# Layer 1's last unit closed partly on TensorE and GpSimd, one latent product moved, and another order of the feed-forward's down products

### What does this kernel compute?

```python
# layer 1 attention, per sequence: 16 heads, 100 queries, 1444 keys
q_big  = rope(einsum(q_hk, w_kc_q));  kv_r = rope(kv_c)
scores = einsum(q_big @ W_qr, kv_r @ W_kr)
attn   = softmax(scores)                       # over the 1444 keys
ctx    = einsum(attn, kv_r) @ w_kc_kv
x      = x + tanh(g_xattn[1]) * (ctx @ Wo.T)
# feed-forward of either layer: 32 (layer 0) or 16 (layer 1) experts and 2 shared tiles
hidden = silu(h @ gate) * (h @ up)             # for every expert
x      = x + tanh(g_ffn) * sum_e weight[token, e] * (hidden_e @ down_e)
```

### Which lines change?

- The last unit's last tile of keys (36 rows) is no longer added by VectorE: TensorE adds it to the total by a second pair of products with ones. The last times_kv comes after the total, and the last batch of them is split (two at slot 93, one at slot 96).
- ScalarE copies that unit's product out of PSUM, and GpSimd instead of VectorE multiplies it by the reciprocals, in four chunks.
- The blank products of "keep_awake" between the last projection's chunks go away; five instead of four come ahead of it.
- The eighth latent product moves from behind the part after the first unit's turn_shift to right ahead of that turn_shift; with it move the ScalarE casts that follow it, which now come ahead of keep_shift.
- In both feed-forwards one down product instead of two follows the 16th and 17th tile, and two from the 18th on; the rest is caught up later.
- In layer 0's feed-forward one spread of the routing weights instead of two goes ahead of the ring's loads, and one more behind each of the first three loads, where it was one behind the third and one behind the sixth.

```diff
--- before.py
+++ after.py
@@ -799,8 +799,9 @@
     SLOTS, SLOT0 = 6, 2
     HIDDEN, SILUS = LAG + 2, 3
     WEIGH_AHEAD = 3
-    WIDE, LOADS_PER_SPREAD, SPREAD_FIRST = 8, 3, 2
+    WIDE, LOADS_PER_SPREAD = 8, 1
     RING = k.weights.RING
+    SPREAD_FIRST = 1 if ALL > RING else n_exp // WIDE
     finished, k.used = k.used, []
 
     with ExitStack() as st:
@@ -897,7 +898,7 @@
 
         def downs_until(n):
 
-            return max(0, min(2 * (n + 1 - LAG), n + 1 - CLOSE))
+            return max(0, min(n + 1 - LAG + max(0, n - LAG - 1), n + 1 - CLOSE))
 
         def downs_with(n):
             return range(downs_until(n - 1), downs_until(n))
@@ -1003,7 +1004,7 @@
         ahead += ([("latent", g - 1)] if g else []) + now[2 * third:]
     left = [("part", i) for i in range(sum(parts_with), AHEAD_PARTS)]
     of_unit_0 = first_part[1] - sum(parts_with)
-    between = {0: [("vo", 2)], 1: [("turn_shift", 0), ("keep_shift", 0)], 2: [("latent", 7)], 3: [("vo", 3)], 4: [("awake", 2)]}
+    between = {0: [("vo", 2)], 1: [("latent", 7), ("turn_shift", 0), ("keep_shift", 0)], 3: [("vo", 3)], 4: [("awake", 2)]}
     ahead += left[:of_unit_0] + [("largest", 0)]
     for n, step in enumerate(left[of_unit_0:]):
         ahead += [step] + between.get(n, [])
@@ -1027,15 +1028,17 @@
         by_slot[at + 2] += [("turn_shift", u), ("keep_shift", u)]
     INVERT_AT, CHUNKS = 9, 4
     PROJECT_AT = (SLOTS + 15, 15, 15, 3)
-    for j in range(NSLOT // 2):
+    for j in range(NSLOT // 2 - 1):
         by_slot[2 * j + 2].append(("sum", j))
+    kv_after = {s: range((s - 1 - BATCH) // 2, (s - 1) // 2) for s in range(BATCH + 1, NSLOT - BATCH + 2, BATCH)}
+    kv_after |= {NSLOT - 3: range(NSLOT // 2 - 4, NSLOT // 2 - 2), NSLOT: (NSLOT // 2 - 2,)}
     for u in range(UNITS):
         last = u == UNITS - 1
         by_slot[SLOTS * (u + 1) + (2 if last else INVERT_AT)].append(("den", u))
         for n in range(CHUNKS):
             at = SLOTS * (u + 1) + (2 if last else INVERT_AT + n * 0)
             by_slot[at].append(("invert", CHUNKS * u + n))
-            if last or n == CHUNKS - 1:
+            if not last and n == CHUNKS - 1:
                 by_slot[at].append(("keep", u * CHUNKS + n))
         by_slot[SLOTS * (u + 1) + PROJECT_AT[u]].append(("project", u))
         if u % 2:
@@ -1071,7 +1074,8 @@
         part_done, part_max, nm_set, sturn, skept, shift_in = (
             sem(n) for n in ("part", "part_max", "nm", "sturn", "skept", "shift_in"))
         summed, summed_p, den_done, inverted, kept_ones = (sem(n) for n in ("summed", "summed_p", "den", "inverted", "kept_ones"))
-        scored, exped, pair, cc_ready, proj, added = (sem(n) for n in ("scored", "exped", "pair", "cc_ready", "proj", "added"))
+        scored, exped, pair, cc_ready, proj, added, kv_copied = (
+            sem(n) for n in ("scored", "exped", "pair", "cc_ready", "proj", "added", "kv_copied"))
         norm, normed = layer_norm(k, 2, st, bank0=6)
         next_norm, _ = layer_norm(k, 3, st, bank0=0)
 
@@ -1265,14 +1269,22 @@
 
         def total_of(pe, u):
 
-            pe.wait_ge(summed, (NKT - 1) * (u + 1))
+            last_unit = u == UNITS - 1
+            pe.wait_ge(summed, (NKT - 1) * (u + 1) - last_unit)
             if u < UNITS - 1:
                 pe.wait_ge(summed_p, (NKT - 1) * (u + 1))
             pe.wait_ge(kept_ones, 1)
             ring_free(pe, ("den", u))
             for up in range(2):
-                last = nc.tensor.matmul(P[64 * up:64 * up + 64, ring_bank["den", u], 0:CH], ones[:], acc[u % 2][:, up, :], start=True, stop=True)
+                last = nc.tensor.matmul(P[64 * up:64 * up + 64, ring_bank["den", u], 0:CH], ones[:], acc[u % 2][:, up, :], start=True, stop=not last_unit)
+            if last_unit:
+                pe.wait_ge(exped, NSLOT)
+                for up in range(2):
+                    last = nc.tensor.matmul(P[64 * up:64 * up + 64, ring_bank["den", u], 0:CH], ones[0:KREST, :],
+                                            pt[(NSLOT // 2 - 1) % PT][0:KREST, up, :], start=False, stop=True)
             last.then_inc(den_done, 1)
+            if last_unit:
+                times_kv(pe, NSLOT // 2 - 1)
 
         def project(pe, u):
 
@@ -1287,8 +1299,6 @@
                     pe.wait_ge(cc_ready, UNITS + h % 4)
                 last = nc.tensor.matmul(P[0:SQ, PROJ_BANK[b], 0:D], cc[b][:, h // 4, (h % 4) * SQ:(h % 4 + 1) * SQ], v1[:, h, :],
                                         start=(h == 0), stop=(h == NH // 2 - 1))
-                if u == UNITS - 1 and h % 4 < 3:
-                    k.keep_awake(AWAKE_BANK, 1)
             if u % 2:
                 last.then_inc(proj, 1)
 
@@ -1307,12 +1317,11 @@
                     scores_by_key(pe, s)
                 for what, i in steps:
                     if (what, i) == ("project", UNITS - 1):
-                        k.keep_awake(AWAKE_BANK, 4)
+                        k.keep_awake(AWAKE_BANK, 5)
                     if what in turn:
                         turn[what](pe, i)
-                if s % BATCH == 1 and BATCH < s < NSLOT + BATCH:
-                    for j in range((s - 1 - BATCH) // 2, (s - 1) // 2):
-                        times_kv(pe, j)
+                for j in kv_after.get(s, ()):
+                    times_kv(pe, j)
             k.keep_awake(AWAKE_BANK, 8)
             next_norm.tensor(pe)
             k.keep_awake(AWAKE_BANK, 3)
@@ -1378,6 +1387,8 @@
                 for what, i in (by_slot[s - 1] if s else []):
                     if what in turn:
                         turn[what](act, i)
+            act.wait_ge(pair, NSLOT // 2)
+            nc.scalar.copy(acc[0][:, 0, :], P[:, 6 + (UNITS - 1) % 2, 0:CH]).then_inc(kv_copied, 1)
             next_norm.scalar_std(act)
             next_norm.scalar_keep(act)
 
@@ -1480,6 +1491,12 @@
                                                 ).then_inc(added_halves, 1)
             for j in range((UNITS - 1) * NKT):
                 add_probs(pool, nc.gpsimd.tensor_tensor, j, slice(1, 2), summed_p)
+            pool.wait_ge(kv_copied, 1)
+            pool.wait_ge(cc_ready, UNITS - 1)
+            for n in range(CHUNKS):
+                pool.wait_ge(inverted, CHUNKS * (UNITS - 1) + n + 1)
+                cols = slice(n * SQ, (n + 1) * SQ)
+                nc.gpsimd.tensor_tensor(cc[NB - 1][:, 1, cols], acc[0][:, 0, cols], rden[:, cols], ALU.mult).then_inc(cc_ready, 1)
 
         together(k, Stage(sync=sync, tensor=tensor, scalar=scalar, vector=vector, gpsimd=gpsimd))
```

### What does the profiler show before the change?

One profiled execution on the slowest core, in us unless ns is written; L12 is line 12 of the kernel. 1 busy time (PEld: TensorE's weight loads), 2 busy tenths in 40 slices (PEclk: granted clock), 3 DMA queues, 4 the chain that ended last, 5 costly groups with the idle time before them and its releaser, 6 DMA issues. The chain is left out here.

```text
span 313.1 us, 5110 instructions; the slowest of 8 cores (308.1 to 313.1 us)
## 1 busy us (share of the span) xinstructions
PE 294.5 (94%) x1820; PEld 235.3 (75%) x1820; DVE 181.7 (58%) x388; ACT 115.1 (37%) x281; POOL 97.7 (31%) x124
## 2 busy tenths in 40 slices
PE   8988899999999978999889999999999999899994
PEld 7766799999999957878457566666655555799993
DVE  2277556213443166899959867997944956364201
ACT  2385732211111153433346554445435451422100
POOL 1000000095444132644506654654644000000370
PEclk9999999999999999999959999999999999999998
DMA  3789669699999029700000000000000000260500
GB/s 99 229 268 324 238 208 351 163 296 272 297 361 309 9 53 317 276 2 1 0 0 2 0 0 2 1 0 2 1 1 2 0 0 2 38 264 4 209 2 26
DMA packets 19433, 36.26 MB, mean 116 GB/s; under 512 B 6582, under 2 KB 11280, under 8 KB 19152
## 3 DMA queue, kind: packets, MB, share of 16 engines
q1 hardware_dynamic: 19408, 35.93, 36.3%
HBM read 35.67 MB, written 0.24 MB: 115 GB/s over the span
## 5 line engine op out<-in xcount | busy, mean ns | idle before, releaser
L872 POOL TENSOR_TENSOR m_hidden<-m_hidden,m_wide 128x200 f32<-128x200 f32 x48 | 32.1, 696 | 100.2 <-DMA m_wide<-route 82.3
L1407 DVE TENSOR_REDUCE a_nmax<-psum 128x1 f32<-128x482 f32 (+3 forms) x78 | 48.5, 649 | 11.8 <-PE psum L1217 11.6
L840 PE MATMUL psum<-xnT,w_expert 128*128 128x200 f32 x288 | 51.7, 334 | 0.0
L1357 ACT ACTIVATE wa<-psum 128x400 f32<-128x400 f32 (+1 forms) x76 | 36.0, 503 | 37.9 <-PE psum L1250 35.2
L840 PEld LDWEIGHTS psum<-xnT,w_expert 128*128 128x128 f32 x288 | 48.8, 190 | 0.7 <-issue 0.6
L866 DVE TENSOR_TENSOR m_hidden<-m_sg,psum 128x200 f32<-128x200 f32 x52 | 18.8, 362 | 52.5 <-ACT m_sg L861 52.2
L861 ACT ACTIVATE m_sg<-psum 128x200 f32<-128x200 f32 x52 | 17.3, 337 | 69.4 <-PE psum L840 69.4
L1249 PE MATMUL psum<-a_qA,a_kHH 128*128 128x400 f32 (+1 forms) x96 | 36.0, 375 | 0.5 <-DMA a_qH<-a_by_tile 0.5
L1424 POOL TENSOR_TENSOR a_acc<-a_acc,wa 128x400 f32<-128x400 f32 (+1 forms) x23 | 30.2, 1311 | 17.9 <-ACT wa L1357 15.5
L1217 PE MATMUL psum<-a_kHH,a_qA 128*128 128x482 f32 (+3 forms) x78 | 33.1, 432 | 2.0 <-DVE a_nmax L1407 2.0
L1250 PE MATMUL psum<-a_qH,a_kL 65*128 65x400 f32 (+1 forms) x96 | 33.3, 347 | 0.0
(11 more groups left out here) (166 smaller groups left out, 390.7 us busy)
## 6 DMA issues: line engine op xcount, KB each, us to landing
w_expert<-in_experts SPq DMA_DIRECT2D x36, 384.0 KB, 10.0
m_w_expert<-in_experts SPq DMA_DIRECT2D x16, 384.0 KB, 7.4
m_wide<-route SPq DMA_DIRECT2D x6, 800.0 KB, 7.1
wvo<-in_wvo SPq DMA_DIRECT2D x1, 2560.0 KB, 18.2
a_wqk<-in_wqk SPq DMA_DIRECT2D x4, 512.0 KB, 9.6
a_wr<-in_wr SPq DMA_DIRECT2D x1, 1024.0 KB, 12.5
wa<-in_wqk SPq DMA_DIRECT2D x1, 960.0 KB, 20.1
rk_rope<-in_rope_k SPq DMA_DIRECT2D x1, 768.0 KB, 10.1
```

The costliest lines, as they stand in the source:

```text
L840: last = nc.tensor.matmul(P[:, s, half * T:(half + 1) * T], w[n % RING][:, c:c + FF], k.xnT[:, kt, :], start=(kt == 0), stop=(kt == KT - 1))
L872: nc.gpsimd.tensor_tensor(hidden[m % HIDDEN][:], hidden[m % HIDDEN][:], wide[:, e, :], ALU.mult).then_inc(weighed, 1)
L1357: nc.scalar.activation(pt[j % PT][0:m, s % 2, :], slot_tile(s), ACT.Exp).then_inc(exped, 1)
L1407: nc.vector.tensor_reduce(of_part(nmax, i), part_tile(i), AX.X, ALU.max, negate=True).then_inc(part_max, 1)
```

### What were the times without the change?

| what | value |
|---|---|
| median of 3 runs | 314.43 us (313.99 to 315.1) |
| the profiled execution's own time | 314.92 us |
| its span on the slowest core (core 1) | 313.1 us |
| spans of all cores | 308.1 to 313.1 us |
| busy on core 1: TensorE, VectorE, ScalarE, GpSimd | 94%, 58%, 37%, 31% |
| granted clock, core 1, 157 to 158 us up to 162 to 163 us | 0.50 in each microsecond |
| mean granted clock in 137 to 165 us, cores 0, 1, 2 | 0.88 |
| the same, cores 3, 4, 5, 7 | 0.94 |
| the same, core 6 | 1.00 |

### What did the forecast say?

TensorE, busy for 94% of the span, was taken to bound the kernel. 314.4 - 3.1 - 0.7 = 310.6 us, set at 311.0 as another core may still lose its clock; range 309.4 to 313.4.

### Did it help?

The kernel now needs 1.2% less time.

The kernel after took 312.09 us, the one before 314.66 us, both medians of 12 runs in turn on one chip: 2.57 us or 0.8% less. The ratio is 0.9883 with a 95% interval of 0.9855 to 0.991. On a second chip it was 0.9901 (0.9868 to 0.9935). Ratios and mean spans are over the fast runs alone, the medians over all, a few slow ones (before up to 348.19 us) among them. So the change saves about 1%, some 3 us.

A forecast was written before the change was run, and what follows sets the result against it.

The forecast's parts named there:

- Start of the scores: Layer 1's first scores: latent product fills TensorE's wait, clock stays up; slowest core gains about 3.1 us, others 0.75.
- Closing of the last unit: First reciprocal to last projection, 4.09 us before: shorter reciprocal chain and a slightly earlier total save 0.7 us.
- no stall in the feed-forward: TensorE idles nowhere in 61.9 to 109 us; ring loads 1.35 us later, used 1.35 us sooner, cause no stall; no gain.
- the way to a slower kernel: Feed-forward: ring loads wait behind spreads, TensorE stalls, its clock falls, about 315.8 us; chance of slower 0.06.

### Why was the prediction right, and where it missed?

**The main cause is TensorE's clock at layer 1's first scores.** The prediction expected that a latent product, put into TensorE's wait ahead of these scores, keeps the clock up, and on seven of the eight cores it does. Before, TensorE waited 1.14 to 1.15 us on every core for the largest maxima, and in that wait or within 2.4 us behind its end the granted clock fell to 0.50, 1.2 GHz, on seven of the eight cores. On the three that lost it earliest a product that takes 0.90 us at full clock then took 1.60. From the end of the feed-forward to the first score the cores took 51.6 us (clock kept) to 53.9 us. With the latent product in that gap it is 50.9 us on seven cores. Of the 2.9 us that a core's mean span lost on the second chip with the whole change (310.83 to 307.97), the move alone gave 2.06 us, and the closing alone 0.75 us, both measured on another chip; the feed-forward's part gave nothing that can be told from zero.

**Clock or order?** Four blank products in the gap, with the latent product left behind the small product that turns the maxima, brought 1.85 us of the 2.06 in the mean span, with 51.6 us to the first score on all eight cores. So it is the clock that pays most. By the stage's length the rest is that the latent product no longer lies between turn and score: 51.6 less 50.9 us, the 0.7 us that the prediction put down for a core whose clock never fell. The mean spans show only 0.2 us of it, with an error of some 0.15 us, and the times none; why the whole core shows less than the stage stays open.

**Does the fall always come?** No: before, with the same wait, one core of eight kept its clock; after, with the gap filled, one of eight still lost it. Over the profiles of all runs, 20 of 24 cores lost it with the wait in place, and 2 of 40 with the gap filled by the latent or by blank products. The core that lost it after did so right behind a microsecond with 0.51 busy, but others went through such a microsecond (core 1 one with 0.52) and kept theirs. Core 7 of the kernel after, where the first score came after 51.9 us in place of 50.9 (length, busy by engine, clock, DMA):

```profile
155.00:156.00 1.00, 0.51 (x3) 0.23 (x2) 0.97 (x3) 0.94 (x4) 0.00 (x0) 1.00 0.00 0
156.00:157.00 1.00, 1.00 (x5) 0.59 (x7) 0.94 (x3) 0.30 (x2) 0.00 (x0) 0.75 0.00 0
157.00:158.00 1.00, 1.00 (x6) 0.27 (x4) 0.89 (x2) 0.00 (x0) 0.00 (x0) 0.50 0.02 4
```

The Trainium skill (TensorE: Matmul & The Clock Gate, "What's actually happening") says that the monitor behind this clock runs freely and doesn't start over with a kernel, so the same instructions may meet it at different moments. That some cores fall and others don't in the same instructions, seven of eight before and one of eight after, fits this; no row here shows the monitor itself, so what picks the core stays open.

**The sum, term by term.** In all 3.4 us were forecast; by the medians it is 2.6 us, by the ratio 3.7 us. Start of the scores: forecast 3.1 us for the core that had lost its clock longest and 0.75 us for one that kept it; measured 3.0 (53.92 to 50.9) and 0.66 (51.56 to 50.90). The first score was to follow the turn after 3.6 us; it did after 3.69. Closing of the last unit: forecast 0.7 us, measured 0.8, but put together differently. The total over the partitions, and with it the first reciprocal, was to start a little sooner; it didn't (the first reciprocal starts 97.15 us behind the first score before, 97.22 us after). The whole gain is in the chain of reciprocals, 0.87 us from the first of them to the addition behind the projection (4.80 to 3.93), where the forecast had 0.5: VectorE's multiplies left the chain, and four reciprocals back to back take 2.69 us, not the 3.1 us that four times 0.78 made. GpSimd's last multiply took 0.40 us, forecast 0.5. The Trainium skill (GPSIMD Engine Reference, "Elementwise — side-by-side cycle accounting") has GpSimd 1.96 times as slow as VectorE on a tensor_tensor of 2048 elements. Here the multiply of 128x100 takes 0.40 us on GpSimd against 0.26 us on VectorE, which read one operand out of PSUM: 1.5 times. It pays all the same, since three of the four run under the reciprocals.

**The step that failed: no stall in the feed-forward.** The prediction had TensorE without idle time in layer 0's feed-forward, and expected no stall from the later ring loads. It was read from core 1, which has none in either kernel. Before, cores 3, 5 and 6 waited 0.6 to 1.5 us for the first weighed tiles (those whose hidden values GpSimd multiplies by the routing weights, once a DMA has spread these). After, those waits are gone from the first feed-forward, and cores 2, 3, 5, 6 and 7 wait 0.4 to 1.7 us for a ring load instead (a tile of weights loaded into a place that an earlier tile has left). On core 3 it is the load of the 24th tile, issued at 64.06 us behind three spreads of 800 KB, and landed at 79 us. That the loads come later, are used sooner and queue behind the spreads was said, and was put down as the way to a slower kernel; what was wrong is the size of the slack. That the miss did no harm to the forecast is luck: the old waits, which a reading of core 1 alone had left out, went away as the new ones came. The first feed-forward is 71.64 us in the mean before and 71.86 after, and the change without that part took 313.35 us against 313.17 us with it. In the second feed-forward, whose order of down products changed too, core 3 after still waited 2.37 us for weighed tiles, and took 41.3 us where most cores take 38.6; the mean over the cores is 38.96 us in both kernels.

**Why one part alone shows less in the time than in the cores.** The time is the slowest core's. With the latent move alone the mean span fell by 2.06 us, the time by 0.31% (interval 0 to 0.61%), about 1 us, and in its profile the slowest cores were those that had started late or waited in the feed-forward. The parts' mean spans add up to the whole's: 2.06 + 0.75 - 0.1 = 2.7 us, against 2.86 us for the whole change. Their ratios add up to a gain of 0.22% only, each with an interval of some 0.3% to either side, against 0.99% for the whole on the other chip. The latent move and the closing alone add up to 0.44%, against 0.84% for the two together on the other chip, which such intervals still allow. How the delays of eight cores combine in a run, and what the second chip does to that, stays open.

### What carries over to other kernels?

Look at the clock's row behind each wait of TensorE, on all cores and not the slowest alone: here a wait of 1.15 us cost up to 2.4 us more through the clock (53.92 less 51.56 us), twice the wait itself. A product that is ready goes first into such a gap (blank ones bring most of it). Judge a small part by stage lengths of all cores and by their mean span, as the slowest core's time hides it. A reordering that empties one wait should be checked for what its loads now queue behind.

### What was not expected of the hardware?

- The start differs by core and run, whatever the kernel: some cores reach the first feed-forward at 38.7 us, others at 35.0. On the late ones the same eight products early in the kernel take 3.03 us (core 0 after) instead of 1.62 (core 1 after), though the clock's row reads 1.00 there. That this is the lower clock is inferred from the durations alone. In seven of the eight profiled executions the slowest core was one that came to the first feed-forward at 38.7 us or later.
- The clock didn't fall behind every long wait. With the whole change core 0 kept 1.00 through a wait of 2.34 us for a ring load; without the feed-forward's part core 3 fell to 0.50 behind one of 2.16 us for weighed tiles, and core 5 of the same execution kept 1.00 through one of 2.82 us. TensorE had been steadily busy ahead of all three.
